# A fused two-layer graph-attention kernel: GpSimd's product for the next factor tile is issued one step earlier

**Profiler page.** The page is one execution under the profiler, slowest core; times in us unless marked ns, Lnnn a source line. Parts: engine busy times, 40 slices in busy tenths (PEclk is TensorE's granted clock), DMA queues, the critical chain, the costliest instruction groups (busy, mean ns, idle before and its releaser), DMA issues.

```text
span 1670.0 us, 34951 instructions
## 1 busy us (share of the span) xinstructions
PE 1366.2 (82%) x11872; PEld 1104.2 (66%) x11920; DVE 1231.3 (74%) x3048; ACT 914.5 (55%) x2183; POOL 717.4 (43%) x799
## 2 busy tenths in 40 slices
PE   5697978979898797988979797897989879798753
PEld 4385866758576675857757585775857667586643
DVE  3337777878687787868768777786877778777867
ACT  4557374663737457373755737366473746637241
POOL 4023533535354363444535343353535436343444
PEclk9899998999999898999989999899999989899877
DMA  5000000101000010000101000010100001000000
GB/s 152 1 26 1 23 23 2 45 1 33 11 15 29 0 44 0 31 13 0 44 0 44 0 22 22 0 44 0 44 0 22 22 0 44 0 10 13 1 20 20
DMA packets 37645, 34.28 MB, mean 21 GB/s; under 512 B 18400, under 2 KB 37600, under 8 KB 37600
## 3 DMA queue, kind: packets, MB, share of 16 engines
q1 hardware_dynamic: 37600, 33.71, 6.6%
HBM read 21.12 MB, written 12.58 MB: 20 GB/s over the span
## 4 chain that ended last, share of the span: by engine, by line
issue 42%; POOL 24%; PE 18%; DVE 8%; ACT 6%; POOLq 1%; DMA 1%; SPq 0%; ACTq 0%; DVEq 0%
PE bank L342 3%; POOL part L957 3%; DVE Mp L596 3%; POOL X L1017 3%; PE bank L344 3%; PE bank L343 3%; POOL xb L992 3%; POOL G L1025 3%; POOL hy L1012 3%; ACT probs L889 2%; POOL h L986 2%; PE bank L415 2%; POOL h L963 2%; PE bank L446 2%; POOL G L1035 2%
## 5 line engine op out<-in xcount | busy, mean ns | idle before, releaser
L596 DVE SCALAR_TENSOR_TENSOR Mp<-bank,d_neg,adj_n 128x256 bf16<-128x256 f32 x768 | 317.4, 475 | 66.8 <-PE bank L362 65.1
L889 ACT ACTIVATE probs<-bank,nmax 128x256 f32<-128x256 f32 x384 | 177.2, 473 | 123.5 <-DVE nmax L717 122.4
L1017 POOL TENSOR_TENSOR X<-G,X 128x792 bf16<-128x792 f32 x64 | 109.3, 1707 | 311.1 <-ACT X L919 311.1
L446 PE MATMUL bank<-probsT,v_sb 128*64 128x256 f32 x768 | 119.1, 436 | 127.5 <-ACT probsT L910 127.5
L717 DVE TENSOR_REDUCE nmax<-bank 128x2 f32<-128x512 f32 x192 | 123.3, 684 | 101.8 <-PE bank L415 101.7
L393 PE MATMUL bank<-X,Mp 128*128 128x66 bf16 x4608 | 187.8, 201 | 2.1 <-DVE Mp L596 2.1
L393 PEld LDWEIGHTS bank<-X,Mp 128*128 128x128 bf16 x4608 | 180.8, 103 | 9.8 <-issue 3.9
L446 PEld LDWEIGHTS bank<-probsT,v_sb 128*64 128x64 f32 x768 | 52.3, 148 | 162.3 <-ACT probsT L910 80.4
L957 POOL TENSOR_TENSOR part<-part 128x198 f32<-128x198 f32 x128 | 75.7, 614 | 177.2 <-DVE part L617 177.2
L362 PE MATMUL bank<-sT,sel 128*128 128x256 bf16 x384 | 81.5, 297 | 63.5 <-DVE Mp L596 54.7
L415 PE MATMUL bank<-kT,qT 64*128 64x256 f32 x768 | 123.0, 444 | 0.0
(11 more groups left out here) (149 smaller groups left out, 3935.6 us busy)
## 6 DMA issues: line engine op xcount, KB each, us to landing
x_sb<-in_x SPq DMA_DIRECT2D x16, 768.0 KB, 4.7
out<-hy SPq DMA_DIRECT2D x32, 384.0 KB, 2.4
adj_u<-in_adj SPq DMA_DIRECT2D x16, 128.0 KB, 4.4
adjT_u<-in_adjT SPq DMA_DIRECT2D x16, 128.0 KB, 2.6
y<-in_Wq SPq DMA_DIRECT2D x1, 576.0 KB, 5.9
hr<-in_Wk SPq DMA_DIRECT2D x1, 576.0 KB, 9.8
hy<-in_Wv SPq DMA_DIRECT2D x1, 576.0 KB, 9.4
gl<-in_Wf SPq DMA_DIRECT2D x1, 576.0 KB, 10.3
```

What stands on the lines that cost most here:

```text
L446: last = nc.tensor.matmul(ctx[side * HD:(side + 1) * HD, g * NODES:(g + 1) * NODES], v_sb[:, 2 * g + k, head * HD:(head + 1) * HD], probsT ...
L596: last = nc.vector.scalar_tensor_tensor(Mp[:, n % 2, k, j, :], o[:, k * NODES:(k + 1) * NODES], d_neg[:, t, head + k:head + k + 1], adj_n[ ...
L889: nc.scalar.activation(probs[:, n % 4, q, :], o[:, q * NODES:(q + 1) * NODES], ACT.Exp, bias=nmax[:, n % 4, q:q + 1], accum_out=rsum[:, n ...
L1017: nc.gpsimd.tensor_tensor(X[:, t, 2, :, :, :].rearrange(f3), G[:, t % 2, :, :, :].rearrange(f3), X[:, t, 1, :, :, :].rearrange(f3), ALU.su ...
```

**Timings so far.**

| | before |
|---|---|
| time, median of 3 | 1670.59 us (1670.39 to 1672.33) |
| the profiled execution's own time | 1671.81 us |
| its span | 1670.0 us |
| PE, PEld busy | 1366.2 us (82%), 1104.2 us (66%) |
| DVE busy | 1231.3 us (74%) |
| ACT busy | 914.5 us (55%) |
| POOL busy | 717.4 us (43%) |
| mean granted clock of TensorE | 0.936 |
| G in L1025, POOL | 64 times, 832 ns each, 53.2 us |
| X third part in L1017, POOL | 64 times, 1707 ns each, 109.3 us |

**Task.**

```python
h = jnp.einsum('bnd,ade->bane', feat_in, W)          # 12 heads of 32
th = jnp.tanh(h)
attn = (th @ w_src) + swap(th @ w_dst)               # source score + target score
attn = jnp.where(attn >= 0, attn, 0.2 * attn)        # leaky
attn = jnp.where(~adj, -999.0, attn)
attn = softmax(attn, axis=-1)
feat_out = elu(attn @ h + b)
gate = sigmoid(feat_in @ H_w.T + H_b)
return gate * feat_out + (1.0 - gate) * feat_in
```

**Modification.** In GpSimd's program the product G of tiles 1, 2 and 3 is issued in steps 6, 8 and 10 rather than 7, 9 and 11, and its block is put ahead of the one with X[t, 2] of the tile before. The order becomes G of tile 0, G of tile 1, X[0, 2], G of tile 2, X[1, 2], G of tile 3, X[2, 2], the four hy, X[3, 2]. The waits of the instruction and its operands are the same. The other engines' programs are the same.

```diff
 FACTORS = (5, 7, 9, 11)
+LEAK_STEPS = (5, 6, 8, 10)
...
+            if p1 is not None and s in LEAK_STEPS:
+                t = LEAK_STEPS.index(s)
+                pool.wait_ge(e_done.sem, e_done.upto(p1, 2))
+                pool.wait_ge(h1_done.sem, h1_done.upto(p1, t + 1))
+                if t >= 2:
+                    pool.wait_ge(x2_done.sem, x2_done.upto(p1, t - 1))
+                nc.gpsimd.tensor_tensor(G[:, t % 2, 1, :, 0:OD], h1[:, t, :, :],
+                                        e_leak[:, t, :].unsqueeze(2).broadcast_to([P, AH, OD]), ALU.mult).then_inc(g2_done.sem, 1)
             if p1 is not None and s - MIDDLE in FACTORS:
                 t = FACTORS.index(s - MIDDLE)
                 f3 = "p r h e -> p (r h e)"
                 pool.wait_ge(x1_done.sem, x1_done.upto(p1, t + 1))
                 nc.gpsimd.tensor_tensor(X[:, t, 2, :, :, :].rearrange(f3), G[:, t % 2, :, :, :].rearrange(f3),
                                         X[:, t, 1, :, :, :].rearrange(f3), ALU.subtract).then_inc(x2_done.sem, 1)
-            if p1 is not None and s in FACTORS:
-                t = FACTORS.index(s)
-                pool.wait_ge(e_done.sem, e_done.upto(p1, 2))
-                pool.wait_ge(h1_done.sem, h1_done.upto(p1, t + 1))
-                if t >= 2:
-                    pool.wait_ge(x2_done.sem, x2_done.upto(p1, t - 1))
-                nc.gpsimd.tensor_tensor(G[:, t % 2, 1, :, 0:OD], h1[:, t, :, :],
-                                        e_leak[:, t, :].unsqueeze(2).broadcast_to([P, AH, OD]), ALU.mult).then_inc(g2_done.sem, 1)
```

**Forecast.** No engine was taken as full; the chain from scores to row maxima, exp and context product bounds the pair. 1.2 + 0.67 - 0.3, about 1.6 us, times 16 pairs gives 25 us, so 1645 us, range 1630 to 1663.

**After the run.** Run time went down by 1.5%.

The changed kernel takes 1645.27 us (median of 4 runs, 1640.84 to 1655.29) against 1671.46 us for the kernel before (1670.39 to 1673.56): 26.2 us less, ratio 0.985 with a 95% interval of 0.9815 to 0.9884. The profiled execution is the fastest of the four, 1640.84 us, with a span of 1639.0 us.

A forecast was written before the change was run, and what follows sets the result against it.

The forecast's parts named there:

- the removed wait: Step 7: ScalarE's cast no longer waits for GpSimd's G, so the exp comes about 1.2 us sooner a pair.
- the collision: Step 5: G of tile 1 follows G of tile 0 beside VectorE's G product and copies, costing 0.3 us a pair.
- The side gain: Step 11: the four hy adds start 0.83 us sooner and end before VectorE's subtraction, giving 0.67 us back a pair.
- the one for tile 2: Step 9: the exp waits for VectorE's maxima anyway, by 0.35 us, so nothing was counted.
- For tile 3: Step 11: VectorE's own half of G is about as late as GpSimd's, so nothing counted except the hy adds.
- may add a little: TensorE: its shorter idle time may add a little gain by its clock; no size was given.

**Why the prediction was right, and where its terms were off.**

The prediction was that the pair gets 1.6 us shorter, 25 us in all, to 1645 us: 1.2 us because the exp of step 8 no longer waits behind a cast that waits for GpSimd, plus 0.67 us because GpSimd's four hy adds end before VectorE's subtraction of tile 3, less 0.3 us for a collision of the two engines in step 5. The kernel took 1645.27 us, against 1671.46 before.

- The main cause of the outcome is the removed wait, the first term. GpSimd's G product of tile 1 used to queue behind 1.69 us of another subtraction, and ScalarE stood idle for it for 1.85 us before a cast that precedes the exps of step 8. With the product of tile 1 alone moved, the kernel took 1649.10 us against 1672.91, and the first exp of step 8 came 10.72 us after the pair's e_leak exp instead of 11.46. With the collision taken out as well it came at 10.29. So the removed wait measured 1.17 us, forecast 1.2, and this holds without the clock, which was full up to that exp in the pairs compared. Only this much of the 1.85 us was on the path, because VectorE's row maxima end the wait next. Of the 23.8 us of that kernel the net of this wait, 0.72 us in 16 pairs, explains 12; the others came with a higher mean granted clock, 0.935 to 0.955 against 0.932 to 0.937.
- The collision measured 0.45 us, forecast 0.3: this term was mis-sized. GpSimd's products of tiles 0 and 1 ran one behind the other, and VectorE's copy of 12 columns took 0.80 us instead of 0.17. The cast of tile 0 and the exp of step 6 moved with it, from 3.89 to 4.34 us. The net at step 8 is 0.72 us, not 0.9. With GpSimd's second product held until the copies were done, the kernel took 1628.22 us.
- The side gain measured 0.66 us a pair, forecast 0.67: the subtraction took 0.97 us instead of 1.64. With the product of tile 3 alone moved, which gives this and nothing else, the kernel took 1666.14 us, 6.8 us less than before.
- The step that failed is the one for tile 2: in step 9 the exp waits for VectorE's row maxima anyway, by 0.35 us, so nothing was counted. That wait was measured while the score matmuls of step 10 ran at the low clock, 2.08 us. In pairs where they ran at full clock, 1.13 us, the maxima came sooner and the wait for GpSimd did hold the exp: with tile 2's product put back the exp of step 10 stood at 18.38 us after the e_leak exp instead of 17.53, and VectorE's subtraction of tile 2 and what follows it 0.59 us later. Yet that kernel took 1634.85 us, less than the changed one.
- For tile 3 nothing was counted in step 11 beside the hy adds, and nothing came: between VectorE's subtractions of tiles 2 and 3 lie 7.55 us before and after.
- TensorE's clock was given one sentence, that it "may add a little". On balance that is what it did, but the sentence had its size too small. With the measured terms, 0.72 + 0.66 = 1.38 us a pair, the sum is 22 us of the 26. What is left, 4 us, no run splits. The uncounted tile 2 alone would give it: 0.59 us in each of the seven pairs whose context product of step 9 and scores of step 10 ran at full clock is an estimate of 4 us. What the clock did is then near nothing on balance, but as the difference of larger amounts: a pair after the change took 95.03 us where the clock was up in steps 9 and 10, 3.7 us less than before, and others took up to 99.98 us where it fell in steps 7 and 8. The kernels with a part of the change put back, or a wait added, show how large it can be. By the same measured terms, with nothing for tile 2, they should have gained 12, 11, 22 and 29 us (tile 1 alone, tile 3 alone, both, and the whole change with the collision taken out). They gained 23.8, 6.8, 36.7 and 44.7 us, so they missed by -4 to +15 us. That the forecast met the median to 0.3 us is therefore mostly luck; the runs of the changed kernel alone spread over 14 us.
- The clock is not the whole cause. With matmuls that no one reads added in the same places to both kernels, at a nearly equal mean clock, the changed one took 1661.31 us and the other 1680.56: 19.3 us less, where equal times would speak for the clock alone. The rows of these two kernels would give 27 us. That filling did not hold the clock at full speed, so what the change is worth at a constant clock remains open.

**What to carry to other kernels.**

An engine that issues in order delays all behind a wait, so moving a producer that has its inputs ahead of one that must still wait costs nothing in work; of the idle time that this removes, count only the part up to the next wait, here 1.17 of 1.85 us. Look at what the moved instruction now runs beside, and hold it back by one wait if a short instruction of the other engine is on the path: the collision took 0.45 us of those 1.17 back. And where a wait was measured in a stretch of low clock, read it a second time in a stretch of full clock before counting it as covered. A median that moves by 1 or 2% in such a kernel doesn't by itself tell which term was right: here it missed the sum of the rows by up to 15 us, while the first exp of step 8 repeated within 0.1 us in all pairs of one kernel that had full clock up to it.

**What the runs showed of the hardware.**

A VectorE instruction that meets one of GpSimd shows it in its own duration, with no idle time in front: a copy of 12 columns took 0.17 us alone, 0.80 us beside the second G product and 1.66 us beside a 1.78 us subtraction of GpSimd, and in the 0.80 us case it ended 0.03 us after GpSimd did. GpSimd is held in the same way: its two products, one behind the other with VectorE's G product beside them, took 2.03 us, where each takes 0.83 alone. The Trainium skill, in "SBUF — State Buffer", section "Who interferes with whom", has the rule: a copy may use the port pair that VectorE shares with GpSimd, a tensor_tensor with two SBUF inputs contends with GpSimd's reads, and the second to issue is fully blocked until the first is done. The trace agrees in both: the copy ended at 720.28 and GpSimd's products at 720.25, and the subtraction with two SBUF inputs took 1.64 us where it began before GpSimd's last hy add had ended, and 0.97 us where it began just as they ended.

TensorE's granted clock moved the time by more than some of the changes did. The same instructions took two times, the context product 1.08 or 1.97 us and the scores 1.13 or 2.08 us, at 2.4 and 1.2 GHz. The Trainium skill's "TensorE: Matmul & The Clock Gate", section "What's actually happening", names these two levels and says that how busy TensorE was lately decides between them; the rows agree on the levels. A low stretch costs where TensorE is on the path: over 2 us before the exp of step 8, about 0.5 us in the projections. Four runs of the changed kernel, in order of their mean granted clock, took 1640.84 us at 0.935, 1643.02 at 0.933, 1647.52 at 0.931 and 1655.29 at 0.924, while those of the kernel before stayed within 8 us in all rounds, at 0.932 to 0.939. The new order of the work is thus less steady than the old one, apart from what it gains in the median. Whether the clock falls was not to be read from the idle time in front: after 2.8 us of idle time at the same place TensorE ran at 2.4 GHz in one pair and at 1.2 GHz in the next.
